# A GRU scan with seven-product input pairs: sums of x moved within the pair, and the opening rebuilt

### What is the reference?

```python
def cell(h, x):
    gi = x @ W_ih + b_ih
    gh = h @ W_hh + b_hh
    i_r, i_z, i_n = jnp.split(gi, 3, axis=-1)
    h_r, h_z, h_n = jnp.split(gh, 3, axis=-1)
    r = jax.nn.sigmoid(i_r + h_r)
    z = jax.nn.sigmoid(i_z + h_z)
    n = jnp.tanh(i_n + r * h_n)
    h_new = (1.0 - z) * n + z * h
    return (h_new, h_new)
...
return x + scan(cell, cond, x)     # x (128, 64, 512), cond (128, 512), W (512, 1536), float32
```

### What does the change do?

It moves steps of the sums: GpSimd makes s34 of the next pair right behind s12, and its low part ahead of the low part of the next x1; ScalarE rounds s34 and the next x1 at the head of the odd step, ahead of its r sigmoid. The first pair's input products are plain (48 matmuls for r and z, where seven products are 42) and need no differences of weights. The differences move from VectorE to GpSimd. A bias is spread by one matmul, with a matrix that picks its rows. Weights are loaded in another order, the state weights mostly to places of their own, and the products of the opening follow that order. The diff, cut to its core:

```diff
@@ tensor
+            def first_product(p, q):
+                pe.wait_ge(x0_lo_ready, p + 1)
+                pair_product(ps_a[q], x0_hi, x0_lo, 0, R11).then_inc(p1_done, 1)
+            def fifth_and_sixth_products(p, q):
+                pe.wait_ge(c_ready, p)
+                pe.wait_ge(s12_lo_ready, p)
+                pair_product(ps_a[q], s12_hi, s12_lo, 1, T2)
+                if p is not first_by_seven:
+                    pe.wait_ge(fifth_ready, p - 1)
+                pair_product(ps_f, s12_hi, s12_lo, 0, T1, opens=True).then_inc(p56_done, 1)
...
-            for c in range(HC):
-                pe.wait_ge(w_lo_ready[(P11A, P11B)[c]], 1)
...
+            pe.wait_ge(x0_hi_ready, 1)
+            for c in range(C):
+                factor = (R11, R21)[c // HC]
+                pe.wait_ge(w_hi_ready, PR[c] + 1)
+                add_product(ps_c, x0_hi[:, chunk[c]], wr_hi[:, factor, c % HC, :], first=c == 0)
+                pe.wait_ge(w_lo_ready[PR[c]], 1)
+                add_product(ps_c, x0_hi[:, chunk[c]], wr_lo[:, factor, c % HC, :])
...
+            plain_products(ps_a[0], x1_hi, x1_lo, ((R11, ()), (R21, ())))
+            plain_products(ps_b, x0_hi, x0_lo, ((R12, (PZ0,)), (R22, (PZ1,))))
             pe.wait_ge(bias_kept, 4)
             new_gate_inputs(x0_hi, x0_lo, 0, first=True)
-            pe.wait_ge(c_ready, 1)
-            pe.wait_ge(w_lo_ready[P21], 1)
-            pair_product(ps_c, x0_hi, x0_lo, 1, R21)
-            pe.wait_ge(s12_lo_ready, 1)
-            pe.wait_ge(w_lo_ready[PT1], 1)
-            pair_product(ps_f, s12_hi, s12_lo, 0, T1, opens=True)
...
+            state_step(0, ps_c, ps_b, True)
+            plain_products(ps_d, x1_hi, x1_lo, ((R12, ()), (R22, ())))
+            new_gate_inputs(x1_hi, x1_lo, 1)
+            first_product(1, 1)
+            for n in (PT1, PT2):
+                pe.wait_ge(w_lo_ready[n], 1)
+            fifth_and_sixth_products(1, 1)
+            state_step(1, ps_a[0], ps_d)
@@ scalar
+            for n in (*PH, PT1, PT2):
                 round_piece(n)
@@ scalar, second_step
-                act.wait_ge(r_sum_ready, t + 1)
-                nc.scalar.activation(r_gate, ps_a[k][:, :], ACT.Sigmoid).then_inc(r_ready, 1)
                 if more:
+                    if not first:
+                        act.wait_ge(p7_done, p)
+                    act.wait_ge(s34_ready, p + 1)
+                    copy(s34_hi[:, :], s34[:, :]).then_inc(s34_hi_ready, 1)
                     act.wait_ge(in_sum_ready, t + 1)
                     act.wait_ge(x_loaded[nxt], loads)
                     copy(x1_hi[:, :], x_raw[nxt][:, :]).then_inc(x1_hi_ready, 1)
-                    act.wait_ge(p7_done, p + 1)
-                    act.wait_ge(s34_ready, p + 2)
-                    copy(s34_hi[:, :], s34[:, :]).then_inc(s34_hi_ready, 1)
+                if first:
+                    round_piece(PT3)
+                    round_piece(PT4)
+                act.wait_ge(r_sum_ready, t + 1)
+                nc.scalar.activation(r_gate, ps_a[k][:, :], ACT.Sigmoid).then_inc(r_ready, 1)
                 act.wait_ge(pre_n_ready, t + 1)
@@ gpsimd
-            def of_pair(p, turn, k):
+            def of_pair(p, turn, k, first=False):
                 low_x0(p, k)
                 sums_12(p, turn, k)
+                sums_34(p, k)
                 low_s12(p)
+                low_s34(p)
+                if first:
+                    low_piece(PT3)
+                    low_piece(PT4)
                 low_x1(p, k)
-                sums_34(p, k)
-                low_s34(p)
...
+            low_x0(0, 0)
+            low_x1(0, 0)
...
+            difference(PT1, raw[:, RAW12, :, :], raw[:, RAW11, :, :])
...
+            pool.wait_ge(w_lo_ready[PH[3]], 1)
+            of_pair(1, 0, 1, first=True)
@@ vector
+            for n in (PZ0, PZ1, PN0, PN1):
+                low_piece(n)
+            split_state(1)
+            for n in PH:
+                low_piece(n)
+            dve.wait_ge(t_raw_ready[PT4], 1)
             low_piece(PT1)
             low_piece(PT2)
```

More of the change, by code:

```diff
@@ L9 @@
 VECTOR_MOVES = 9
-WARM_UP = 4
+WARM_UP = 14
 GATE_R, GATE_Z, GATE_N = range(3)
@@ L14 @@
 R11, R21, R22, T1, T2, T3, T4 = range(7)
+R12 = T4
 BIAS_R, BIAS_ZR, BIAS_IN, BIAS_HN = range(4)
+ROWS, LOW_ROWS = 6, 32
 def build(nc, x_t, x_last, cond, cond_t, w_ih, w_hh, b_ih, b_hh, out_t):
@@ L55, in build @@
         table_probe = sb("table_probe", [P, 2])
-        ones = sb("ones", [2, P], f32r)
-        minus_ones = sb("minus_ones", [2, P], f32r)
         x_raw = [sb(f"x_raw{s}", [P, D]) for s in range(UNROLL)]
@@ L63, in build @@
         x1_lo = sb("x1_lo", [P, D], f32r)
-        s12 = sb("s12", [P, D])
+        s_raw = sb("s_raw", [P, 2, D])
+        s12, s34 = (s_raw[:, n, :] for n in range(2))
         s12_hi = sb("s12_hi", [P, D], f32r)
         s12_lo = sb("s12_lo", [P, D], f32r)
-        s34 = sb("s34", [P, D])
         s34_hi = sb("s34_hi", [P, D], f32r)
@@ L79, in build @@
         r_gate, z_gate, r_ghn, n_gate, h_less_n = (scratch[:, n, :] for n in range(5))
[L80 to L90, removed]
+        out_both = sb("out_both", [P, 2, D])
+        out_sb = [out_both[:, n, :] for n in range(2)]
+        bias_raw = scratch[0:LOW_ROWS + ROWS, 0, :]
+        bias_row = wh_hi[0:LOW_ROWS + ROWS, GATE_Z, 0, :]
+        pick = wh_hi[0:LOW_ROWS + ROWS, GATE_Z, 1, :].rearrange("p (n m) -> p n m", n=4)
+        fifth = raw[:, 0, 0, :]
         ps_a = [bank(f"ps_a{s}") for s in range(2)]
@@ L105, in build @@
         k0, k1 = slice(0, HC), slice(HC, C)
[L106 to L129, removed]
+        raw_r = [raw[:, at, c:c + 1, :] for at in (RAW11, RAW21) for c in range(HC)]
+        raw_n = [raw[:, at, :, :] for at in (RAWN0, RAWN1)]
@@ new lines, in build @@
+        raw_h = [scratch[:, 1:3, :], scratch[:, 3:5, :], out_both[:, :, :], s_raw[:, :, :], *raw_n]
+        pieces = [(raw_r[c], (w_ih, c, c + 1, GATE_R), wr_hi[:, (R11, R21)[c // HC], c % HC:c % HC + 1, :],
+                   wr_lo[:, (R11, R21)[c // HC], c % HC:c % HC + 1, :]) for c in range(C)]
+        pieces += [(raw[:, at, :, :], (w_ih, c, c + HC, GATE_Z), wr_hi[:, n, :, :], wr_lo[:, n, :, :])
+                   for at, c, n in ((RAW12, 0, R12), (RAW22, HC, R22))]
+        pieces += [(raw_n[k], (w_ih, cs.start, cs.stop, GATE_N), wn_hi[:, cs, :], wn_lo[:, cs, :])
+                   for k, cs in enumerate((k0, k1))]
@@ new lines, in build @@
+        pieces += [(raw_h[2 * n + k], (w_hh, cs.start, cs.stop, g), wh_hi[:, g, cs, :], wh_lo[:, g, cs, :])
+                   for n, g in enumerate(STATE_ORDER) for k, cs in enumerate((k0, k1))]
+        pieces += [(raw[:, at, :, :], None, wr_hi[:, n, :, :], wr_lo[:, n, :, :])
+                   for n, at in ((T1, RAW11), (T2, RAW22), (T3, RAW12), (T4, RAW21))]
+        PR, (PZ0, PZ1, PN0, PN1), PH = range(C), range(C, 2 * C), range(2 * C, 2 * C + 6)
+        PT1, PT2, PT3, PT4 = range(2 * C + 6, 2 * C + 10)
@@ L131, in build @@
+        loaded_over = {PH[4]: PN0, PH[5]: PN1}
+        state_piece = {(g, k): PH[2 * n + k] for n, g in enumerate(STATE_ORDER) for k in range(2)}
         w_loaded = {n: sem(f"w_loaded{n}") for n, (_, source, _, _) in enumerate(pieces) if source}
-        w12_loaded = sem("w12_loaded")
         bias_loaded = sem("bias_loaded")
@@ L140, in build @@
         blank_ready = sem("blank_ready")
-        ones_ready = sem("ones_ready")
+        rows_blank = sem("rows_blank")
+        pick_ready = sem("pick_ready")
+        pick_blank = sem("pick_blank")
+        pick_filled = sem("pick_filled")
+        bias_zr_ready = sem("bias_zr_ready")
         bias_hi_ready = sem("bias_hi_ready")
@@ L219, in load_piece @@
                 sp.dma_start(to, rows(source)).then_inc(w_loaded[n], 16)
-            for n in (P11A, P11B, PN0, PN1, P21):
+            for n in PR:
                 load_piece(n)
-            sp.dma_start(raw[:, RAW12, :, :], rows((w_ih, 0, HC, GATE_Z))).then_inc(w12_loaded, 16)
-            load_piece(P22)
+            load_x(1, 1)
+            for n in (PZ0, PZ1, PN0, PN1):
+                load_piece(n)
             sp.dma_start(hT[:, :], cond_t[:, :]).then_inc(cond_t_loaded, 16)
[L226 to L232, removed]
+            for n in PH:
                 load_piece(n)
@@ L235, in _ @@
                 load_x(u, u)
-            load_piece(PH_Z1)
+            sp.dma_start(h[1][:, :], cond[:, :]).then_inc(cond_loaded, 16)
             def step(t, u, more):
@@ L309, in state_step, with spread_bias, plain_products @@
                 state_products(GATE_Z, z_bank, t, first_step).then_inc(z_sum_ready, 1)
[L311 to L317, removed]
+            def spread_bias(out, n, first=True):
+                nc.tensor.matmul(out[:, :], pick[:, n, :], bias_row, start=first, stop=False,
+                                 skip_group_check=True).then_inc(bias_in_bank, 1)
+            def plain_products(out, a_hi, a_lo, factors, first=False):
+                for k, (factor, waits) in enumerate(factors):
```

(239 more changed lines are left out.)

8 lines of the change are left out of this document (removed).

### Where does the old version spend its time?

How to read it: one execution, slowest core, us unless ns; L and a number is a source line. 1 busy time by engine, 2 the same in 40 slices (tenths; PEclk the granted TensorE clock), 3 DMA queues, 4 the chain that set the end, 5 groups by cost and what they waited for, 6 DMA issues and landing times.

```text
span 1097.0 us, 13178 instructions
## 1 busy us (share of the span) xinstructions
PE 1055.3 (96%) x4435; PEld 835.6 (76%) x4435; DVE 589.9 (54%) x1265; ACT 489.0 (45%) x1102; POOL 269.9 (25%) x262
## 2 busy tenths in 40 slices
PE   5799999999999999999999999999999999999997
PEld 3577787777787777787777777777877777877775
DVE  3865455455455455455455455455455455455454
ACT  4544445344445344345344345344445344445342
POOL 4422212222212222212222212212212212212210
PEclk9999999999999999999999999999999999999999
DMA  4410110110110110110110110110110110110100
GB/s 144 144 39 20 38 39 19 38 38 19 38 38 19 38 38 19 38 38 19 38 38 19 38 38 19 38 38 19 38 38 19 38 38 19 38 38 19 39 29 20
DMA packets 22306, 40.81 MB, mean 37 GB/s; under 512 B 2323, under 2 KB 2579, under 8 KB 22294
## 3 DMA queue, kind: packets, MB, share of 16 engines
q1 hardware_dynamic: 22000, 40.12, 11.2%
q10 hardware_dynamic: 294, 0.54, 0.1%
HBM read 23.87 MB, written 16.78 MB: 37 GB/s over the span
## 4 chain that ended last, share of the span: by engine, by line
PE 77%; POOL 12%; issue 5%; ACT 3%; DVE 2%; DMA 0%; ACTq 0%; POOLq 0%; DVEq 0%
PE ps_a L264 24%; PE ps_in L264 16%; PE ps_b L264 13%; PE ps_c L264 12%; PE ps_hn L264 8%; POOL x_lo L552 4%; PE ps_f L264 4%; POOL s_lo L552 4%; POOL s L573 2%; POOL s L571 2%; ACT x_hi L416 2%; DVE wr_lo L622 1%; DVE scratch L625 0%; DMA scratch<-b_hh 0%; PE ps_d L264 0%
## 5 line engine op out<-in xcount | busy, mean ns | idle before, releaser
L552 POOL TENSOR_TENSOR x_lo<-x_raw,x_hi 128x512 fp32r<-128x512 f32 x64 | 86.2, 1346 | 707.2 <-ACT x_hi L416 707.2
L695 DVE TENSOR_TENSOR scratch<-scratch,ps_hn 128x512 f32<-128x512 f32 x64 | 44.0, 688 | 310.7 <-PE ps_hn L264 310.7
L416 ACT ACTIVATE hT<-hT_blocks 32x128 f32<-32x128 f32 x441 | 135.4, 307 | 66.9 <-DVE hT_blocks L629 62.5
L637 DVE COPY hT<-hT_blocks 32x128 f32<-32x128 f32 x567 | 123.4, 218 | 8.9
L264 PE MATMUL ps_in<-wn_hi,x_hi 128*128 128x512 f32 x256 | 102.4, 400 | 4.8 <-POOL wn_lo L552 4.5
L264 PE MATMUL ps_hn<-wh_hi,hT_hi 128*128 128x512 f32 x256 | 101.4, 396 | 1.2 <-DVE wh_lo L622 1.2
L264 PE MATMUL ps_in<-wn_lo,x_hi 128*128 128x512 f32 x256 | 102.0, 398 | 0.0
L264 PE MATMUL ps_in<-wn_hi,x_lo 128*128 128x512 f32 x256 | 101.9, 398 | 0.0
L264 PE MATMUL ps_hn<-wh_hi,hT_lo 128*128 128x512 f32 x256 | 101.3, 396 | 0.0
L264 PE MATMUL ps_hn<-wh_lo,hT_hi 128*128 128x512 f32 x256 | 101.3, 396 | 0.0
L416 ACT ACTIVATE s_hi<-s 128x512 fp32r<-128x512 f32 x64 | 40.4, 632 | 125.2 <-POOL s L573 88.3
(11 more groups left out here) (140 smaller groups left out, 2405.1 us busy)
## 6 DMA issues: line engine op xcount, KB each, us to landing
out_t<-out_sb SPq DMA_DIRECT2D x63, 256.0 KB, 2.0
x_raw<-x_t SPq DMA_DIRECT2D x62, 256.0 KB, 2.7
raw<-w_hh SPq DMA_DIRECT2D x6, 512.0 KB, 3.8
raw<-w_ih SPq DMA_DIRECT2D x5, 512.0 KB, 8.2
x_raw<-x_t ACTq DMA_DIRECT2D x2, 256.0 KB, 5.6
raw<-w_ih SPq DMA_DIRECT2D x2, 256.0 KB, 4.5
hT<-cond_t SPq DMA_DIRECT2D x1, 256.0 KB, 9.2
h<-cond SPq DMA_DIRECT2D x1, 256.0 KB, 6.0
```

What stands on the lines that cost most here:

```text
L416: return nc.scalar.activation(to, what, ACT.Copy)
L552: return tt(to, what, hi.bitcast(f32), sub)
L637: last = nc.vector.tensor_copy(to, what)
L695: tt(r_ghn, r_gate, ps_hn[:, :], mult).then_inc(r_ghn_ready, 1)
```

### How fast was the old version?

| what | before |
|---|---|
| median of 3 executions | 1097.09 us (1097.05 to 1098.54) |
| profiled execution, its own time | 1099.03 us |
| its span | 1097.0 us |
| mean granted TensorE clock, share of full speed | 0.996 |
| PE, TensorE's matmuls | 1055.3 us, 96%, 4435 instructions |
| DVE, VectorE | 589.9 us, 54% |
| ACT, ScalarE | 489.0 us, 45% |
| POOL, GpSimd | 269.9 us, 25% |

### Faster or slower?

The edit saved 3.1% of the run time.

| what | before | after |
|---|---|---|
| median | 1097.07 us | 1062.72 us (1062.66 to 1064.69) |
| ratio to before | 1 | 0.9688, 95% interval 0.9671 to 0.9705 |
| profiled execution, its own time | 1099.03 us | 1062.66 us |
| its span | 1097.0 us | 1060.6 us |
| mean granted TensorE clock | 0.996 | 0.997 |

The kernel is 34.4 us faster.

The account below looks back on a forecast made before the run. The prediction took TensorE to set the loop's time, with one pause per pair. From 1097.1 us it took 24.2 for the loop and 15 for the opening, giving 1057.9; it predicted 1058 us, range 1052 to 1067.

Parts of the forecast that it names:

- The loop: In the loop, TensorE's whole wait for the low part of s34 goes: 0.78 us a pair, 24.2 us in 31 pairs.
- the pause: TensorE's stop at the first matmul of each pair's first window, for s34's low part: recorded 16.6 us, priced 24.2 us.
- The next limit: In the loop the state binds next: low halves done at 538.51 us, state products could start at 538.66, just fitting.
- The opening: Before the loop, step 1's state products start at 46 us, not 61.48: a gain of 15 us; could be 42 or 54.
- the 34 us: In the opening, loads and low parts should let step 0's state products end near 34 us.
- The wait behind step 0: In the opening, ScalarE's copy into ps_c comes about 7 us later, and the new state's blocks behind it another 5.
- The strongest way to slower: Two ScalarE copies, about 1.25 us, fall on the state's path in 31 pairs, opening gains nothing: 1111.7 us; slower 0.02.

### Why was the prediction nearly right, and which term was too large?

**The main cause.** The kernel became 34.4 us faster, 1097.1 to 1062.7 us, by two gains that act apart. The larger is the loop's: GpSimd makes s34 (a sum of the pair's inputs) and its low part ahead of the low part of the next odd x, and TensorE no longer stops at the first matmul of each pair's first window. The new order alone, in the old kernel, gave 23.8 us (ratio 0.9784, 0.9768 to 0.9800). The rest, about 10.7 us, is the rebuilt opening: step 1's state products begin at 50.73 us in place of 61.48. With the loop's order put back the new opening alone took 1086.34 us, a ratio of 0.9885 (0.9869 to 0.9902), and step 1's state products began at 50.62 us. Beside its own run of before, which took 1098.97 us, that is 12.6 us less; against the 1097.07 us of before in the result it is 10.7 us.

**The loop: right, with its size.** The prediction priced the pause from the distance of starts, 0.78 us a pair and 24.2 us in all, not by its record of 16.6 us. The pair's period fell from 32.97 to 32.20 us. The record counts the 0.54 us in which nothing ran. Of the other 0.24 us, 0.16 is the end of the matmul ahead, whose record of 0.40 us is longer than the 0.23 us to the next start in a dense row, and 0.08 comes behind the first matmul after the pause, 0.31 us to the next start in place of 0.23.

**The next limit: right.** The prediction had the state's low halves fit without the pause, just. They are done 0.38 us ahead of the first state product, where the forecast left 0.15, and TensorE waits for nothing between 52 and 1040 us. Most of the wider margin is one VectorE step on the state's path, the subtraction of n from the state: in the kernel before it ran beside GpSimd's low part of s34 and took 1.35 us (at 531.41), in the kernel after, with GpSimd idle, 0.69 (at 509.62).

**Which half of the new order does it: not foreseen.** The prediction took GpSimd's and ScalarE's moves as one. With ScalarE's rounding put back behind the odd r sigmoid the kernel took 1067.20 us, and the loop still had no wait: the low part of s34 came 2.9 us ahead of its use. Only the opening lost, some 3 us, 2.41 of them in one wait, since the low parts of two differences came late.

**The opening: the direction right, its size too large.** The prediction said that loads and low parts should let step 0's state products end near 34 us, and from there put step 1's at 46 us, a gain of 15. They ended at 39.04, and the gain was 10.75 us. That step, the way to the end of step 0's state products, was mis-sized: the prediction gave no working for the 34 us, and none of its terms has VectorE slowed by GpSimd. The change moved the differences of weights to GpSimd, and while GpSimd worked from 13.5 to 27.3 us, VectorE's low parts of the n weights took 2.9 us each where they otherwise take 1.3, and the halves of the state 2.0 in place of 0.4. TensorE stopped for 1.62 and 3.49 us, and behind the second stop it ran for about 3 us at the lower clock (granted 0.50 from 29.4 to 32.8 us), 0.43 us a matmul.

With the differences cut to one column the kernel took 1054.91 us: these low parts fell to 1.3 and 0.4 us, both stops and that slow stretch went, step 0's state products ended near 30.5 us, ahead of the 34 forecast, and step 1's began at 43.09 us. So the disturbance cost 7.6 us, and the forecast of 34 lay between the ends with and without it. (The profiled execution of the kernel after also held the lower clock from 8.6 to 13.0 us, granted 0.61, ahead of the first difference; that is not the cause, since in the kernel with the first product moved ahead the clock was granted in full there, and its first state product came at 28.82 us against 28.86.) The trace of the kernel before already had the effect, where GpSimd's low parts of the n weights ran until 25.93 us: a VectorE difference of 128x1024 beside them took 3.38 us, and another, with GpSimd idle, 1.21.

```profile
20.27 5.66 POOL L552 TENSOR_TENSOR wn_lo<-raw,wn_hi 128x1024 fp32r<-128x1024 f32 x2 [6.28 <-ACT wn_hi L416]
23.64 3.38 DVE L625 TENSOR_TENSOR scratch<-raw 128x1024 f32<-128x1024 f32 x1
34.74 1.21 DVE L625 TENSOR_TENSOR raw<-raw 128x1024 f32<-128x1024 f32 x1
```

The Trainium skill says this of the two engines in GPSIMD Engine Reference, section Key points: GpSimd shares its SBUF interfaces with VectorE and contends with VectorE instructions that have two SBUF inputs. The trace agrees: the slowed low parts have two SBUF inputs, while in the loop a VectorE multiplication with one input in a PSUM bank took 0.69 us with GpSimd at work (522.91, beside a sum at 522.77), as it does alone.

**The wait behind step 0: right.** The prediction had ScalarE's copy into the bank of the r sums wait for the next pair's first product at the end of 7 us of other products, and the state's move behind it, 12 us from step to step. It was 11.69 us. With the first product moved ahead it was 9.80 us, with no stop, and the kernel took 1061.55 us.

**Where the opening's gain came from** is read from the two traces; beyond its sum it was not isolated. PE's waits up to step 1's state products fell from 18.2 to 9.4 us. Gone are 5.9 us for the low parts of the bias rows, 4.5 us for GpSimd's low parts of the n weights, 2.7 us for a bank combined late, 1.9 us for a sum's low part and 1.6 us for low parts of the state weights; new are the stops on VectorE (3.5 and 1.6 us), at the copy and the state (0.9 and 0.5 us) and for the first r weights (0.9 and 0.8 us). Spreading the bias fell from 12 matmuls in 5.45 us to 7 in 1.83 us, in part because the twelve started 0.43 us apart and the seven 0.23. The six extra input matmuls cost 1.4 us at 0.233 us each, an estimate.

**The strongest way to slower** was ScalarE's two copies ahead of the odd r sigmoid landing on the state's path. They did not: in the loop ScalarE ended them at 532.61 and then stood idle for 4.22 us, until the r sums were there at 536.84.

### What carries over to other kernels?

Price a short, recurring stop by the distance between starts around it, not by its idle record, and ask which engine's order makes the late operand: here the new order of two helpers' queues was worth 23.8 us, and the loop kept all of it with ScalarE's rounding back behind its sigmoid. When work moves from one helper engine to another, do not take the remaining engine's durations from its quiet stretches, but from rows where both worked: here four differences, 7.4 us of VectorE's time in the kernel before, took 12.2 us on GpSimd, slowed VectorE's own steps beside them by a factor of two to five, and cost 7.6 us. In an opening, put the product that releases the next state first, ahead of plain work that nothing waits for; here that was worth 1.6 us by the traces.

### What did the runs show of the hardware that was not expected?

The same kernel's executions differ by about 1.5 us (before: 1097.02 to 1098.54), and the traces show one place that can make such a difference. In the last odd step TensorE stops for 1.9 us on the state. In the profiled execution of before, the state products behind that stop start 0.43 us apart (granted clock 0.52 from 1082 to 1085 us), in the kernel after 0.23 us (1.00 from 1046 to 1050 us), behind a stop of the same length:

```profile
1081.82 0.57 PE L264 MATMUL ps_a<-wh_hi,hT_hi 128*128 128x512 f32 x1 [1.93 <-DVE hT_lo L643]
1082.18 0.63 PE L264 MATMUL ps_a<-wh_lo,hT_hi 128*128 128x512 f32 x1
1082.61 0.63 PE L264 MATMUL ps_a<-wh_hi,hT_lo 128*128 128x512 f32 x1
```

and after:

```profile
1046.98 0.50 PE L255 MATMUL ps_a<-wh_hi,hT_hi 128*128 128x512 f32 x1 [1.94 <-DVE hT_lo L657]
1047.31 0.40 PE L255 MATMUL ps_a<-wh_lo,hT_hi 128*128 128x512 f32 x1
1047.54 0.40 PE L255 MATMUL ps_a<-wh_hi,hT_lo 128*128 128x512 f32 x1
```

From the first to the tenth of them are 3.75 us in place of 2.20: nine matmuls at 1.2 in place of 2.4 GHz, 1.55 us, which makes most of the difference between 36.4 us (the spans) and 34.4 us (the medians). Why the clock falls in one execution and not in another stays open.
